# Macaron block with causal attention on one core: the list of dense steps made by clocks in nanoseconds from slot 48 on

### What does this kernel compute?

```python
x = x + 0.5 * ffn(layernorm(x))
x = x + attn(layernorm(x))      # qkv, rotary embedding, causal softmax, projection
x = x + 0.5 * ffn(layernorm(x))
# ffn: xr, xk = mixes of x with the row before it (mu_r, mu_k)
#      sigmoid(xr @ W_r.T) * (square(relu(xk @ W_k.T)) @ W_v.T)
```

### What does the change do?

The slots before 48 are placed as before (`place_early`, the old loop). From slot 48 on `place` keeps a clock in nanoseconds for each engine, moved on by a table of how long each step holds its engine and when its result is seen. Per slot TensorE gets the score tile, the maxima, at most one transpose, then dense units: the first one whenever one is ready, more for as long as the bank that the next score or maximum needs is modelled as not yet free. The other engines are filled with ready steps up to the modelled end of the slot. Where rows of q and k or of maxima are needed, the list asserts no slot any more, but adds steps ahead of that slot until they are there. The targets of the next batch's feed-forward and attention steps move 6 to 20 slots sooner. What a step computes is unchanged. The diff, cut to its core:

```diff
+SWITCH = 48
...
+    TAKES = {"f_st0": (335, 470), "f_st1": (600, 760), "f_rstd": (1600, 1700), "f_x0": (490, 645), "f_x1": (490, 645), "f_T": (440, 640),
+             "f_xn": (477, 645), "f_dif": (1270, 1330), "f_k0": (397, 530), "f_k1": (397, 530), "f_r0": (397, 530), "f_r1": (397, 530),
...
+    EXP = {128: (157, 333), 256: (264, 440), 384: (370, 547), 512: (477, 653)}
+    MAX = {128: (192, 410), 256: (330, 535), 384: (465, 670), 512: (600, 800)}
...
+    GHZ = 2.36
+    HEARD_PE = 200
+    UNIT = 4 * CH / GHZ
+    TICK = 900
...
-        return at - BSLOTS - 44 + 18 * c
+        return at - BSLOTS - 50 + 18 * c
...
-            s("PE", "f_R", p, 4, t, ("f_K", p, 0), ("f_r1", p, 3))
+            s("PE", "f_R", p, 4, t, ("f_K+", p, 0), ("f_r1", p, 3))
...
-                t = FIRST + 12 + 6 * c + 10 * (c // 2) if b == 0 else (b - 1) * BSLOTS - 10 + 18 * c
+                t = FIRST + 12 + 6 * c + 10 * (c // 2) if b == 0 else (b - 1) * BSLOTS - 16 + 18 * c
...
-                        t = (b - 1) * BSLOTS + (104 + 22 * c if pair else -4 + 18 * c)
+                        t = (b - 1) * BSLOTS + (90 + 20 * c if pair else -10 + 18 * c)
...
+    def ready(self, now, after):
+        return all(self.done.get((n, i), math.inf) <= now for n, i, lag in after)
+
+    def can_make(self, name, i, slot, now):
...
+    def fill(self, e, slot, limit):
+
+        now = self.clock[e]
+        while True:
+            key = self.pick(e, slot, now, limit + self.SLACK[e] - now if now < limit else -1)
+            if key is None and now >= limit:
+                break
+            if key is None:
+                later = self.soonest(e, slot, now)
+                if later > limit:
+                    break
+                now = later
+                continue
+            if key[0][2:] == "x0":
+                self.xt_before[key], self.xt = self.xt, key
+            pace, seen = self.TAKES.get(key[0], (240, 4900))
+            self.at[e][slot].append(key)
+            self.slots[key] = slot
+            self.done[key] = now + seen
+            now += pace
+            self.todo -= 1
+        self.clock[e] = max(self.clock[e], now)
...
+    def unit(self, slot, now):
+
+        free = self.free_banks(now)
+        if free and self.current is None:
+            key = self.pick("PE", slot, now)
+            if key:
+                self.hold(key, free[0])
+                self.done[key[0] + "+", key[1]] = now
+                self.current = key, 0
+        if self.current is None:
+            return 0
+        key, u = self.current
+        self.at["PE"][slot].append((*key, u))
+        self.current = (key, u + 1) if u + 1 < self.steps[key][1] else None
+        if self.current is None:
+            self.finish(key, slot, now + self.UNIT + 150)
+        return self.UNIT
...
+    def place_early(self):
...
+            pe = self.clock["PE"] = max(self.clock["PE"], now if slot < 0 or slot >= n_scores else 0)
+            k, units = score_at.get(slot), units_at.get(slot, ())
+            needs = [(f"rows{NT - 1}" if u >= NH else f"part{NT - 1}", u // NU) for u in units]
+            needs += [] if k is None else [("m_rows" if k >= NH else "h_rows", k // GSLOTS)]
...
+            if k is not None:
+                pe = max(pe, exped.get(k - NS, 0), self.done["m_rows" if k >= NH else "h_rows", k // GSLOTS])
+                qc, kb = TICKS[k // G % NTK]
+                width = QC - max(0, kb - KQ * qc) * P
+                pe += width / self.GHZ
...
+            made = {}
+            for u in units:
+                m, v = divmod(u, NU)
+                pe = max(pe, taken.get(u - NM, 0), self.done[(f"rows{NT - 1}" if u >= NH else f"part{NT - 1}"), m])
+                i, j, piece = UNITS[v] if m else UNITS_FIRST[v]
+                span = min(QC, (i + 1) * P - piece * QC)
+                pe += span / self.GHZ
+                made[u] = span, pe + self.HEARD_PE
+            pe = self.turn(slot, pe)
+            n = 0
+            while True:
+                soon = max(exped.get((k or 0) + 1 - NS, 0), max([taken.get(u + 1 - NM, 0) for u in units], default=0))
+                if n and (HALF_MAX <= slot < n_scores and soon < pe + 150 or pe > now + self.TICK and not HALF_MAX <= slot < n_scores):
+                    break
+                took = self.unit(slot, pe)
+                if not took:
+                    break
+                pe += took
+                n += 1
+            if slot in self.bursts:
+                for n, qc, kb, width, last in self.bursts[slot]:
+                    pe += 4 * width / self.GHZ
+                    if last:
+                        self.done["pv", NQC * n + qc] = pe + 100 + self.HEARD_PE
+                pe += 245
+            self.clock["PE"] = pe
+            now = max(now + self.TICK, pe) if slot < 0 or slot >= n_scores else pe
+            if k is not None:
+                start = max(self.clock["ACT"], scored)
+                pace, seen = self.EXP[width]
+                exped[k] = start + seen
+                self.clock["ACT"] = start + pace
+            self.fill("ACT", slot, now + 400)
+            self.fill("DVE", slot, min([made[u][1] for u in units], default=now))
+            for u in units:
+                span, at = made[u]
+                start = max(self.clock["DVE"], at)
+                pace, seen = self.MAX[span]
+                taken[u] = start + seen
+                self.clock["DVE"] = start + pace
+            if k is not None and k % G == G - 1 and kb >= KQ * qc:
+                self.clock["POOL"] = max(self.clock["POOL"], exped[k]) + 586
+            self.fill("POOL", slot, now)
+            self.fill("SP", slot, now)
```

More of the change, by code:

```diff
@@ L83 @@
 class Plan:
+    TAKES = {"f_st0": (335, 470), "f_st1": (600, 760), "f_rstd": (1600, 1700), "f_x0": (490, 645), "f_x1": (490, 645), "f_T": (440, 640),
+             "f_xn": (477, 645), "f_dif": (1270, 1330), "f_k0": (397, 530), "f_k1": (397, 530), "f_r0": (397, 530), "f_r1": (397, 530),
+             "f_relu": (477, 665), "f_sq": (500, 675), "f_tanh": (477, 645), "f_u": (600, 735), "f_xadd": (1222, 1330),
+             "a_st0": (335, 470), "a_st1": (600, 760), "a_rstd": (1600, 1700), "a_x0": (490, 645), "a_x1": (490, 645), "a_T": (440, 640),
+             "a_xn": (477, 645), "a_vc": (477, 645), "a_bias": (1222, 1330), "r_b0": (356, 530), "r_b1": (356, 530), "r_swap": (240, 3600),
+             "r_cos": (1350, 1700), "r_sin": (700, 840), "r_add": (603, 740), "r_hi": (519, 680), "r_rest": (1170, 1500), "r_mid": (519, 680),
+             "r_low": (1170, 1500), "store": (60, 2500), "load": (60, 3800), "h_fin": (700, 900), "h_T": (130, 400), "h_copy": (156, 330),
+             "h_rows": (240, 2500), "m_fin": (900, 1000), "m_T": (130, 400), "m_copy": (157, 330), "m_rows": (60, 2500),
+             "y_copy": (477, 645), "y_out": (120, 3500), "y_recip": (159, 300), "y_back": (60, 2700), "y_in": (120, 4500),
+             "y_mul": (1300, 1400), "xp": (604, 740), "b_add": (328, 450)}
+    EXP = {128: (157, 333), 256: (264, 440), 384: (370, 547), 512: (477, 653)}
+    MAX = {128: (192, 410), 256: (330, 535), 384: (465, 670), 512: (600, 800)}
     RATE = {"PE": 1.0, "ACT": 0.5, "DVE": 0.6, "POOL": 0.85, "SP": 1.4}
     AHEAD = {"PE": 1.5, "ACT": 0.5, "DVE": 0.5, "POOL": 0.8, "SP": 1.4}
+    GHZ = 2.36
+    HEARD_PE = 200
+    UNIT = 4 * CH / GHZ
+    TICK = 900
     EARLY = 16
@@ L100, in __init__ @@
         self.bank, self.nth, self.xt_before = {}, {}, {}
+        self.done = {}
         self.place()
@@ L145, in describe @@
             s("ACT", "f_sq", p, 0.55, t, ("f_relu", p, 0))
-            s("PE", "f_R", p, 4, t, ("f_K", p, 0), ("f_r1", p, 3))
+            s("PE", "f_R", p, 4, t, ("f_K+", p, 0), ("f_r1", p, 3))
             s("ACT", "f_tanh", p, 0.47, t, ("f_R", p, 1))
-            s("PE", "f_V", p, 4, t, ("f_R", p, 0), ("f_sq", p, 2))
+            s("PE", "f_V", p, 4, t, ("f_R+", p, 0), ("f_sq", p, 2))
             s("DVE", "f_u", p, 0.61, t, ("f_V", p, 1), ("f_tanh", p, 2))
@@ L212, in describe @@
                 before = (b - 1) * NCH + 2 * qc + 1 if n % NG == 1 else -1
-                s("ACT", "y_copy", k, 0.48, done + 1, ("y_out", k - NQC, 4))
+                s("ACT", "y_copy", k, 0.48, done + 1, ("y_out", k - NQC, 4), ("pv", k, 0))
                 s("SP", "y_out", k, 1.6, done + 1, ("y_copy", k, 1), ("y_in", m - NQC, 4))
@@ L231, in describe, with can_make_at, ready_at @@
             s("SP", "load", i, 1, 4 * (i - 2 * NCH))
-    READER = {"f_T": "f_xn", "f_K": "f_relu", "f_R": "f_tanh", "f_V": "f_u", "a_T": "a_xn", "r_QK": "r_b0",
+    EMPTIER = {"f_T": "f_xn", "f_K": "f_relu", "f_R": "f_tanh", "f_V": "f_u", "a_T": "a_xn", "r_QK": "r_b0",
               "a_V": "a_vc", "p_P": "xp", "m_T": "m_copy", "h_T": "h_copy", "b_P": "b_add"}
-    def can_make(self, name, i, slot):
+    SLACK = {"ACT": 250, "DVE": 400, "POOL": 1300, "SP": 300}
+    def can_make_at(self, name, i, slot):
         _, _, _, early, after = self.steps[name, i]
```

(140 more changed lines are left out.)

### Where does the old version spend its time?

The page is one execution under the profiler, slowest core; times in us unless marked ns, Lnnn a source line. Parts: engine busy times, 40 slices in busy tenths (PEclk is TensorE's granted clock), DMA queues, the critical chain, the costliest instruction groups (busy, mean ns, idle before and its releaser), DMA issues.

```text
span 3110.3 us, 56224 instructions
## 1 busy us (share of the span) xinstructions
PE 2962.3 (95%) x18245; PEld 1665.9 (54%) x18245; DVE 2475.0 (80%) x7302; ACT 2159.2 (69%) x4802; POOL 1566.6 (50%) x2190
## 2 busy tenths in 40 slices
PE   6899999999999999999999999999999999999997
PEld 4444555555555555555555555555555555555444
DVE  3888888888888888888888887888888888887872
ACT  4477777777777777777777777777767777777664
POOL 5455555555455455555555455454555555454323
PEclk9899999999999999999999999999999999999999
DMA  3443343343434352342443333343442532433421
GB/s 99 79 84 65 64 100 66 83 90 72 86 77 88 69 97 67 76 99 60 91 87 68 88 77 84 80 85 76 79 93 59 98 81 67 93 76 71 83 60 39
DMA packets 202585, 245.49 MB, mean 79 GB/s; under 512 B 68405, under 2 KB 104245, under 8 KB 202293
## 3 DMA queue, kind: packets, MB, share of 16 engines
q1 hardware_dynamic: 202293, 241.90, 37.5%
HBM read 53.48 MB, written 51.38 MB: 34 GB/s over the span
## 4 chain that ended last, share of the span: by engine, by line
PE 66%; DVE 12%; ACT 8%; POOL 6%; issue 6%; DMA 1%; SPq 1%; POOLq 0%; DVEq 0%; ACTq 0%
PE ps_y L735 14%; PE ps_s L704 12%; PE ps_m L714 11%; PE ps_d L794 7%; PE ps_d L788 6%; PE ps_d L791 5%; PE ps_d L800 5%; ACT pt_sb L830 4%; DVE ps_m L943 3%; PE ps_d L781 3%; PE ps_d L742 2%; DVE mx_sb L946 2%; PE ps_d L804 2%; POOL pt_sb L1075 2%; DVE dif_sb L974 2%
## 5 line engine op out<-in xcount | busy, mean ns | idle before, releaser
L830 ACT ACTIVATE pt_sb<-ps_s 128x512 f32<-128x512 f32 (+1 forms) x3039 | 1451.6, 495 | 816.9 <-PE ps_s L704 806.7
L943 DVE CUSTOM_DVE_ANT_0 ps_m<-ps_m,mask_sb 128x128 f32<-128x128 f32 (+3 forms) x2048 | 990.3, 498 | 370.7 <-PE ps_m L714 355.9
L704 PE MATMUL ps_s<-qr_sb,kr_sb 99*128 99x512 bf16 (+1 forms) x3039 | 994.5, 329 | 50.4 <-ACT pt_sb L830 39.3
L714 PE MATMUL ps_m<-kr_sb,qr_sb 96*128 96x512 bf16 (+3 forms) x3072 | 1000.1, 329 | 37.9 <-DVE mx_sb L943 27.7
L946 DVE TENSOR_REDUCE mx_sb<-ps_m 128x1 f32<-128x512 f32 x1024 | 697.9, 682 | 105.7 <-PE ps_m L714 97.3
L1075 POOL TENSOR_SCALAR_AFFINE_SELECT pt_sb<-pt_sb 128x512 f32<-128x512 f32 x512 | 331.4, 647 | 833.8 <-ACT pt_sb L830 833.3
L735 PE MATMUL ps_y<-pt_sb,v_sb 128*32 128x512 f32 (+3 forms) x6144 | 589.9, 494 | 3.6 <-POOL pt_sb L1075 2.7
L704 PEld LDWEIGHTS ps_s<-qr_sb,kr_sb 99*128 99x128 bf16 x3039 | 291.8, 96 | 510.0 <-issue 229.7
L714 PEld LDWEIGHTS ps_m<-kr_sb,qr_sb 96*128 96x128 bf16 x3072 | 302.0, 98 | 319.2 <-DVE mx_sb L943 71.1
L800 PE MATMUL ps_d<-axn_sb,wqk_sb 128*128 128x256 f32 x1024 | 305.3, 396 | 3.9 <-ACT axn_sb L872 3.9
L735 PEld LDWEIGHTS ps_y<-pt_sb,v_sb 128*32 128x32 f32 x6144 | 154.6, 109 | 285.9 <-issue 258.3
(11 more groups left out here) (96 smaller groups left out, 3465.5 us busy)
## 6 DMA issues: line engine op xcount, KB each, us to landing
kr_sb<-part_sb SPq DMA_DIRECT2D x378, 128.0 KB, 4.4
qr_sb<-part_sb SPq DMA_DIRECT2D x378, 128.0 KB, 4.7
y_way<-yt_sb SPq DMA_DIRECT2D x128, 256.0 KB, 2.7
sw_sb<-qb_sb SPq DMA_DIRECT2D x496, 64.0 KB, 2.0
x_sb<-x SPq DMA_DIRECT2D x64, 256.0 KB, 2.8
yn_sb<-y_way SPq DMA_DIRECT2D x64, 256.0 KB
den_sb<-r_way SPq DMA_DIRECT2D x64, 256.0 KB
out<-x_sb SPq DMA_DIRECT2D x64, 256.0 KB, 2.2
```

Source lines behind the costliest of these rows:

```text
L704: eng.matmul(score_bank(slot)[:, 0:width], kr_sb[0:KR + NP, n % RS, j, kb * P:(kb + 1) * P], qr_sb[0:KR + NP, n % RS, j, q0:q0 + width], s ...
L714: eng.matmul(ps_m[:, u % NM, 0:width], qr_sb[0:KR, n % RS, j, i * P:(i + 1) * P], kr_sb[0:KR, n % RS, j, piece * QC:piece * QC + width], s ...
L830: eng.activation(pt_sb[:, buffer, j, column:column + width], score_bank(slot)[:, 0:width], ACT.Exp, scale=SCALE).then_inc(exped, 1)
L943: eng.tensor_tensor_reduce(ps_m[:, u % NM, 0:width], ps_m[:, u % NM, 0:width], mask_sb[:, m0:m0 + width], 1.0, -3e38, ALU.add, ALU.max, be ...
```

### How fast was the old version?

| Of the kernel before | Value |
|---|---|
| Time, median of the runs | 3116.66 us |
| The profiled execution's own time | 3112.07 us |
| Its span in the profile | 3110.3 us |
| TensorE matmul (PE) busy | 2962.3 us (95%) |
| VectorE (DVE) busy | 2475.0 us (80%) |
| ScalarE (ACT) busy | 2159.2 us (69%) |
| GpSimd (POOL) busy | 1566.6 us (50%) |
| Mean granted TensorE clock | 0.991 |

### What happened to the run time?

The kernel needs nearly the same time, 0.48% less.

The changed kernel takes 3099.72 us (median) against 3114.37 us for the kernel before, measured beside it: a ratio of 0.9952, 95% interval 0.9941 to 0.9963. That is 15 us, 0.5%, where 75 us had been forecast. The profiled execution took 3100.36 us, its span is 3098.6 us.

What follows compares the result with a forecast made beforehand. The prediction took TensorE to bound the kernel where the list changes; 3116.66 us less 75 us, about 2.6% of some 2,900 us, gave about 3040 us, with a range of 2960 to 3115 us.

Steps and rivals of the forecast that it cites:

- TensorE bounds the middle, and the change can win only time in which it stands: Middle, 400 us: matmuls busy 388.64 us; no matmul is removed, so open idle time of 11.36 us, 2.8%, can be won.
- The waits for exponentials that free a score bank are there to be won: Weight loads in the middle: 21.7 us of 385 waiting for exponentials; with 6.2 us for maxima, 27.9 us or 7.2%.
- The list puts further units just where a bank is late: TensorE's slots: further dense units where a bank is late, none where the next step is ready; before, about one per slot.
- 75 us, 2.6% of the middle: Gain of about 2.6% of some 2,900 us behind the unchanged first slots: 75 us, at the lower end of 2.8% to 7%.
- Slower would come from long VectorE steps ahead of maxima: Denser filling puts VectorE's long dense steps ahead of maxima TensorE awaits: about 3200 us; chance 0.11 of over 2% slower.
- The cost of a stall: One 656 ns VectorE step holding TensorE up in each of 128 feed-forward chunks was put at 84 us.

### Why the prediction had the direction right and the size wrong

The forecast was 3040 us, 75 us faster; the kernel became 15 us faster (3114.37 to 3099.72 us, ratio 0.9952). The main cause of the small gain: the list made by clocks wins some 45 us and gives some 30 of them back at one place per batch, where VectorE stands in front of a rotary-embedding step (the sine step) whose swapped data a DMA has not yet landed. So of the 60 us that are missing from the forecast, some 30 were won and lost again, and some 30 were not won at all. The loss is shown by moving only that one step per batch (3 slots down in VectorE's order) and one copy of q and k rows (behind the swap in the DMA order) in the otherwise unchanged list: 3068.70 us beside 3113.33 for the kernel before, ratio 0.9858, interval 0.9844 to 0.9872. The share given back is 0.9952 - 0.9858 = 0.94% of 3114 us, 29 us. The traces account for about as much: TensorE's long stalls at this place (those over 0.95 us, batches 1 to 11) fell from 21.3 to 1.2 us, and its time at half clock from 30.7 to 10.2 us, worth up to 10 us. With the one step moved alone, without the copy, the kernel took 3090.74 us (ratio 0.9933); the copy's move alone was not run.

Point by point:

- *TensorE bounds the middle, and the change can win only time in which it stands.* Held. The steps that free TensorE's banks cost what they did (512-wide exponential 603 to 599 ns, 512-wide maximum 681 to 683 ns), and TensorE stood as long as before: 66.5 us of 300 to 2800 us before, 67.2 after. With the late place mended it stood for 47.5 us, 19.0 less, while 13 batches of the middle took 42.6 us less than before: the rest was won in time that the trace, with its modelled ends of matmuls, counts as busy.
- *The waits for exponentials that free a score bank are there to be won.* Held in kind. Over 300 to 2800 us the weight loads' wait fell from 143.6 to 91.1 us, and the loads of transposes, not named in the prediction, lost waits of 31.3 and 13.4 us.
- *The list puts further units just where a bank is late.* Wrong. Counted in the two lists, slots 48 to 3071 (192 slots make a batch, a dense unit is one 256-column product): before, 842 slots have no unit, 2000 one and 182 two; after, 660 have none, 2364 one, and none has two. The list spreads the units evenly; it does not stack them.
- *75 us, 2.6% of the middle.* This term was too large even without the late place: with it mended the whole gain is 45 us, 1.5% of the 2,900 us. The forecast took a gain nearly as large as TensorE's open idle time (2.8%), and the list moved less of the waits than that: over 300 to 2800 us, with the late place mended, the weight loads still wait 91.0 us for exponentials and 47.8 for maxima, against 143.6 and 42.2 before. What would win the rest was not tried.
- *Slower would come from long VectorE steps ahead of maxima.* Right engine, wrong mechanism. VectorE was not computing (the forecast had one step of 0.7 us per feed-forward chunk) but standing, for a DMA that lands late, which the forecast put at nothing: VectorE's wait for the swap grew from 8.4 to 68.5 us, up to 6.8 us at a time. The diff and the trace show how it came about: the table has the swap's data seen 3600 ns after its place, as a constant, and a step is placed as soon as that clock says ready. The credits had kept 6 slots, some 5.9 us, between swap and sine step; the list made by clocks has 4 in the commonest case, and at this place the swap came right behind 1 MB of row copies and attention outputs. The four parts of the swap take 2.5 us to issue, for which the table has 0.24, and there the last landed 2.7 to 7.0 us after its own issue in batches 2 to 13 and 9.0 us in batch 1, against a median of 2.0 us over the middle before.
- *The cost of a stall.* The forecast priced a stall at its length. Where TensorE had been busy for only 0.55 us of 3, the granted clock was 0.50, the 1.2 GHz level, for the next 6 us. Between 200 and 2950 us it stood at half clock for 30.7 us (3.4 before, 10.2 with the place mended). At half speed the 27.3 us more are up to 14 us of TensorE's work, beside 21.3 us of long stalls at that place. The Trainium skill says in "TensorE: Matmul & The Clock Gate", Part 1, that the array's clock is gated between 1.2 and 2.4 GHz by how busy it has been; the trace agrees, with the 0.50 behind the 0.55 us.

On the swap's landing, the Trainium skill ("DMA: Bandwidth & Descriptors", HWDGE ordering in "Queues, rings and completion order") says that each DMA engine takes the descriptors of a ring in the ring's order. The trace agrees in this: 256 KB of rows moved from ahead of the swap to behind it took the median landing of its last part from 3.9 us, with the sine step already moved, to 2.0.

Neither half of the change is faster by itself. The sooner targets with the old credits took 3141.65 us (ratio 1.0080), the clocks with the old targets 3173.18 us (1.0185), and the clocks with a longer landing time for the swap in the table 3133.41 us (1.0057). In each of these two lists made by clocks another landing was late in every second batch (rows of q and k with the old targets, rows and softmax denominators with the longer landing time), and batches of 180 to 185 us alternate with batches of 191 to 203. What remains open: the changed kernel does worse in batches 1 to 5 (190.1 us in the mean from the first score tile of one to that of the next; 187.6 before) than in 6 to 13 (185.0; 187.5 before). With the late place mended the two are 184.7 and 184.0, so that most of the difference is this place; but why the swap lands later there (5.9 to 7.0 us in batches 3 to 5, 2.7 to 5.6 in 6 to 13) was not tried.

### What carries over to other kernels?

A static order made by a clock model is as good as its worst landing: the exponentials and whole-tile maxima cost the same in both kernels within 1%, but the swap took 8.9 us in batch 4 from its issue to the step that needs it, where the table had 3.6, and an engine that stands for such a landing keeps everything behind it in its order. Give steps that need a DMA slack by the latest landing under load, not by the usual one, and keep large copies from standing right ahead of it: here the step moved alone gave 3090.74 us, the step and one copy 3068.70, but a longer landing time in the table, which made the whole list anew, 3133.41. Compare the periods of the repeating part in the trace, not the total: here five slow batches hid eight fast ones. To price one place, move that one step in the finished list; changing a number of the model makes another list with other coincidences.

### What did the runs show of the hardware?

A DMA of 64 KB that landed in 2.0 us in the median before took 7.0 us in batch 4 of the changed kernel, where 1 MB had been issued in the 8 us ahead of it and the DMA engines were 0.64 to 0.73 busy in stretches of 3 us, although their share of the whole middle is only 0.35. In batch 1 such a DMA took 9.0 us. And a stall of 2.5 to 4.3 us of an otherwise full TensorE, in front of maxima that waited behind the late swap, was followed by a stretch at half clock in each of its four worst cases (batches 1, 3, 4 and 5).
